# Side work of a state-space stage at other units, and two layer normalisations in rounds

## The diff under test

In the passes, the unit after which a piece of side work is done:

| engine, work | before | after |
|---|---|---|
| ScalarE: copy of the output | 3 | 4 |
| ScalarE: copies of z | 4, 5 | 5, 6 |
| ScalarE: Silu of z | 15 | 7 |
| ScalarE: copies of xi (4) | 6, 7, 8, 9 | 8, 9, 10, 10 |
| ScalarE: Silu of xc | 10 | 11 |
| ScalarE: copies of xp | 12 | 13 |
| TensorE: dt (4) | 11 | 12, 13 |
| ScalarE: copies of dt (4) | 13, 14 | 15, 17 |
| ScalarE: Exp, Ln of the softplus | 16, 17 | 18, 19 |
| VectorE: sum of the softplus | 19, 20 | 20, 21 |
| GpSimd: delta * xc | 23, 25 | 24, 26 |
| ScalarE: columns of the next layer | 24 | 27 |
| taps of the next layer (3 times) | VectorE, 26 | GpSimd, 13 |

The store and the replication of delta, of delta * xc and of B and C are issued in another order. Both layer normalisations work in four rounds of four tiles; the second one is part of the block before it, where the addition to x goes from GpSimd to VectorE. The tables of the passes lie where attention had a window tile, so that their loads are issued in that block too.

```diff
-def layer_norm(nc, whole, tag, x, xn, columns, ident, loads, ahead=(), finish=None, pads=None):
+def layer_norm(nc, whole, d, x, xn, columns, ident, ahead):
...
         @block.sync
         def _(sp):
-            for dst, src in loads:
-                sp.dma_start(dst, src).then_inc(loaded, 16)
+            rows = d["x"].rearrange("(t p) c -> p t c", p=P)
+            for n in range(N):
+                sp.dma_start(x[:, four(n), :], rows[:, four(n), :]).then_inc(x_loaded[n], 16)
+            sp.dma_start(ident[:, :], d["ident"]).then_inc(id_loaded, 16)
             load_ahead(sp, ahead)
...
-            pool.tensor_tensor(rstd[:, :], var[:, :], power[:, :], ALU.pow).then_inc(rstd_done, 1)
+            for n in range(N):
+                pool.wait_ge(var_done, n + 1)
+                pool.tensor_tensor(rstd[:, four(n)], var[:, four(n)], power[:, four(n)], ALU.pow).then_inc(rstd_done, 1)
...
+            for n in range(N):
+                dve.wait_ge(x_loaded[n], 16)
+                for t in range(4 * n, 4 * n + 4):
+                    dve.bn_stats(stats[:, t, :], x[:, t, :]).then_inc(stats_done, 1)
+                for t in range(4 * n, 4 * n + 4):
+                    dve.wait_ge(stats_done, t + 1)
+                    dve.bn_aggr(mv[:, t, :], stats[:, t, :]).then_inc(mv_done, 1)
+                dve.wait_ge(mv_done, 4 * n + 4)
+                dve.tensor_scalar(var[:, four(n)], mv[:, four(n), 1], LN_EPS, None, ALU.add).then_inc(var_done, 1)
+                if n >= 2:
+                    normalised(n - 2)
+            for n in range(N - 2, N):
+                normalised(n)
...
-def project_and_mix(nc, whole, d, ident, o_all, x, mix_gate, w_proj, bias, loaded):
+def project_mix_normalise(nc, whole, ident, o_all, x, mix_gate, xn, columns, w_proj, bias, loaded, start_loads, pads):
...
-                pool.wait_ge(s["mul_done"], n + 1)
-                pool.tensor_tensor(x[:, tt, :], x[:, tt, :], mix[:, tt, :], ALU.add).then_inc(s["x_done"], 1)
+                pool.wait_ge(s["var_done"], n + 1)
+                pool.tensor_tensor(rstd[:, tt], var[:, tt], power[:, tt], ALU.pow).then_inc(s["rstd_done"], 1)
...
+                dve.tensor_tensor(x[:, tt, :], x[:, tt, :], mix[:, tt, :], ALU.add).then_inc(s["x_done"], 1)
...
             for n in range(N):
                 mixed(n)
+                if n >= 1:
+                    normalised(n - 1)
+            normalised(N - 1)
...
                 if K + 1 < PASSES:
-                    keep(K + 1)
-                    for sg in range(SG - 1):
-                        rep_states(K + 1, sg)
+                    store_states(sp, mb, K + 1)
+                    rep_states(K + 1, 0)
+                    store_delta(sp, mb, K + 1)
+                    rep_states(K + 1, 1)
+                    store_drive(sp, mb, K + 1)
                     for i in range((K + 1) * DG, (K + 1) * DG + RING_D):
                         rep_channels(i)
-                    rep_states(K + 1, SG - 1)
+                    for sg in range(2, SG):
+                        rep_states(K + 1, sg)
...
-                    if following and p == 11:
-                        for i in range(4):
-                            dt(K + 1, i)
+                    if following and 12 <= p < 14:
+                        dt(K + 1, 2 * (p - 12))
+                        dt(K + 1, 2 * (p - 12) + 1)
...
-                    if p == 3 and 0 < K < PASSES - 1:
+                    if p == 4 and 0 < K < PASSES - 1:
                         copy_out(K - 1, 0)
                         copy_out(K - 1, 1)
-                    if 4 <= p < 6:
-                        copy_z(K, 2 * (p - 4))
-                        copy_z(K, 2 * (p - 4) + 1)
-                    if p == 15:
+                    if 5 <= p < 7:
+                        copy_z(K, 2 * (p - 5))
+                        copy_z(K, 2 * (p - 5) + 1)
+                    if p == 7:
                         silu_z(K)
                     if following:
-                        if 6 <= p < 10:
-                            copy_xi(K + 1, p - 6)
+                        if 8 <= p < 10:
+                            copy_xi(K + 1, p - 8)
                         if p == 10:
+                            copy_xi(K + 1, 2)
+                            copy_xi(K + 1, 3)
+                        if p == 11:
                             silu_xc(K + 1)
-                        if p == 12:
+                        if p == 13:
                             copy_xp(K + 1, 0)
                             copy_xp(K + 1, 1)
-                        if 13 <= p < 15:
-                            copy_dt(K + 1, 2 * (p - 13))
-                            copy_dt(K + 1, 2 * (p - 13) + 1)
-                        if p == 16:
+                        if p in (15, 17):
+                            copy_dt(K + 1, p - 15)
+                            copy_dt(K + 1, p - 14)
+                        if p == 18:
                             soft_exp(K + 1)
-                        if p == 17:
+                        if p == 19:
                             soft_ln(K + 1)
...
+            def taps_of(l):
+
+                pool.wait_ge(w_loaded[l % 2], 48 * (l // 2 + 1))
+                pool.wait_ge(taps_loaded, 16 * (l + 1))
+                pool.tensor_tensor(w_conv[:, :, :], w_conv[:, :, :], w[:, l % 2, 0:INNER].unsqueeze(1).to_broadcast([P, TAPS, INNER]),
+                                  ALU.mult).then_inc(s["taps_ready"], 1)
+
             for U in range(PASSES * UNITS):
                 drive_of(U)
-                if U // UNITS + 1 < PASSES and U % UNITS in (23, 25):
-                    du_of(U // UNITS + 1, U % UNITS // 2 - 11)
+                if U % (BATCH * UNITS) == 13 and U // UNITS + 2 < PASSES:
+                    taps_of(U // (BATCH * UNITS) + 1)
+                if U // UNITS + 1 < PASSES and U % UNITS in (24, 26):
+                    du_of(U // UNITS + 1, U % UNITS // 2 - 12)
                 if U >= 2 and on_pool(U - 2):
                     weigh(U - 2)
...
-                    if following:
-                        if 19 <= p < 21:
-                            delta_of(K + 1, p - 19)
-                        if p == 26 and K % BATCH == 0 and K + 2 < PASSES:
-                            taps_of(K // BATCH + 1)
+                    if following and 20 <= p < 22:
+                        delta_of(K + 1, p - 20)
```

More of the change, by code:

```diff
@@ L1 @@
 import itertools
+import math
 from contextlib import ExitStack
@@ L60, in load_ahead @@
         sp.dma_start(dst, src).then_inc(loaded, 16)
-def layer_norm(nc, whole, tag, x, xn, columns, ident, loads, ahead=(), finish=None, pads=None):
-    loaded, stats_done, mv_done, var_done = (whole.sem(f"{tag}_{n}") for n in ("loaded", "stats_done", "mv_done", "var_done"))
-    rstd_done, norm_done, turned, copied, padded = (
-        whole.sem(f"{tag}_{n}") for n in ("rstd_done", "norm_done", "turned", "copied", "padded"))
+def layer_norm(nc, whole, d, x, xn, columns, ident, ahead):
+    N = TOK // HALF
+    x_loaded = [whole.sem(f"a_x_loaded{n}") for n in range(N)]
+    id_loaded, stats_done, mv_done, var_done, power_set = (
+        whole.sem("a_" + n) for n in ("id_loaded", "stats_done", "mv_done", "var_done", "power_set"))
+    rstd_done, norm_done, turned, copied = (whole.sem("a_" + n) for n in ("rstd_done", "norm_done", "turned", "copied"))
@@ L69, in layer_norm @@
     with ExitStack() as st:
         c = Core(nc, st)
[L71 to L76, removed]
+        stats = c.sb("a_stats", [P, TILES, 6])
+        mv = c.sb("a_mv", [P, TILES, 2])
+        var = c.sb("a_var", [P, TILES])
+        power = c.sb("a_power", [P, TILES])
@@ L83, in _ @@
             load_ahead(sp, ahead)
-            if finish:
-                finish(sp)
         @block.gpsimd
         def _(pool):
[L90 to L93, removed]
-            pool.tensor_tensor(rstd[:, :], var[:, :], power[:, :], ALU.pow).then_inc(rstd_done, 1)
+            pool.memset(power[:, :], -0.5).then_inc(power_set, 1)
+            pool.wait_ge(power_set, 1)
@@ L105, in _, with normalised @@
[L105 to L110, removed]
+            def normalised(n):
+                dve.wait_ge(rstd_done, n + 1)
+                for t in range(4 * n, 4 * n + 4):
+                    dve.tensor_scalar(xn[:, t, :], x[:, t, :], mv[:, t, 0:1], rstd[:, t:t + 1],
+                                      ALU.subtract, ALU.mult).then_inc(norm_done, 1)
@@ L112, in _ @@
+            for n in range(N - 2, N):
+                normalised(n)
         @block.tensor
         def _(pe):
-            if loads:
-                pe.wait_ge(loaded, 16 * len(loads))
+            pe.wait_ge(id_loaded, 16)
             for t in range(TILES):
@@ L121, in _ @@
         def _(act):
-            for n in range(TOK // HALF):
+            for n in range(N):
                 act.wait_ge(turned, 4 * (n + 1))
@@ L698, in project_and_mix @@
         prow = c.ps("d_prow", [P, 2, HALF])
+        stats = c.sb("n_stats", [P, TILES, 6])
```

(31 more changed lines are left out.)

74 lines of the change are left out of this document (39 added, 35 removed).

## What the kernel has to compute

```python
x = L0_attn_x                                    # (2, 1024, 128)
xn = _layernorm(x, axis=-1)
s = _L0_attn_ref(xn, ...)
g = _silu(_L0_ffn_ref(xn, ...))
x = x + s * g
xn = _layernorm(x, axis=-1)
s = _L1_attn_ref(xn, ...)                        # DEPTH = 4 of _mamba_layer
g = _silu(_L1_ffn_ref(xn, ...))                  # 15 experts, top 3, and a shared one
x = x + s * g

def _mamba_layer(x, in_w, cw, cb, xp_w, dtw, dtb, A_log, D, ow):
    xz = einsum('bld,ed->ble', x, in_w)
    xi, z = split(xz, 2)                         # 256 channels each
    xc = silu(causal_conv(xi, cw, 4 taps) + cb)
    dt, Bm, Cm = split(einsum('bld,ed->ble', xc, xp_w), [8, 24])
    delta = softplus(einsum('blr,dr->bld', dt, dtw) + dtb)
    # 16 states of each channel: h = exp(delta * A) * h + (delta * xc) * B;  y = sum(h * C) + xc * D
    y = _selective_scan(xc, delta, -exp(A_log), Bm, Cm, D) * silu(z)
    return einsum('bld,od->blo', y, ow)
```

## Baseline

| | before |
|---|---|
| time, median of 3 runs | 1835.26 us (1826.43 to 1837.32) |
| the profiled execution's own time | 1830.9 us |
| span of its profile | 1829.1 us |
| VectorE busy | 1362.9 us (75%) |
| TensorE busy (matmul) | 1292.8 us (71%) |
| GpSimd busy | 896.7 us (49%) |
| ScalarE busy | 888.5 us (49%) |
| VectorE scans of the passes (three groups) | 292.7 + 146.3 + 98.1 us, 2.29 us each |
| VectorE products with C (L1720) | 234.8 us in 192, 1.22 us each |
| the first drive of the passes begins at | 893.17 us |

### One profiled run, no edit

The page is one execution under the profiler, slowest core; times in us unless marked ns, Lnnn a source line. Parts: engine busy times, 40 slices in busy tenths (PEclk is TensorE's granted clock), DMA queues, the critical chain, the costliest instruction groups (busy, mean ns, idle before and its releaser), DMA issues.

```text
span 1829.1 us, 22494 instructions
## 1 busy us (share of the span) xinstructions
PE 1292.8 (71%) x7296; PEld 560.8 (31%) x7296; DVE 1362.9 (75%) x1764; ACT 888.5 (49%) x910; POOL 896.7 (49%) x483
## 2 busy tenths in 40 slices
PE   5669999999999699999772753727538265383433
PEld 2233333333335356777520211202102021020101
DVE  6586777777751412333689989899898998989997
ACT  2305655665666245223473473744737447365342
POOL 4420000000000202000487879888798887988985
PEclk9898999999999799999885776857658576685656
DMA  5540110120000001221122326224262242612420
GB/s 174 145 95 6 35 23 12 34 33 1 1 2 1 25 12 44 109 87 43 57 84 106 147 95 229 94 93 161 95 230 94 92 161 83 237 64 92 174 80 12
DMA packets 56669, 153.65 MB, mean 84 GB/s; under 512 B 8901, under 2 KB 16630, under 8 KB 56294
## 3 DMA queue, kind: packets, MB, share of 16 engines
q1 hardware_dynamic: 56602, 152.80, 25.2%
HBM read 127.80 MB, written 24.77 MB: 83 GB/s over the span
## 4 chain that ended last, share of the span: by engine, by line
DVE 14%; PE 10%; ACT 9%; issue 9%; POOL 8%; DMA 0%; SPq 0%; DVEq 0%; ACTq 0%; POOLq 0%
DVE m_decay L1700 9%; PE m_aside L1399 5%; POOL xn L1624 4%; ACT m_decay L1580 3%; DVE early L1700 3%; POOL early L1624 2%; DVE m_prod L1720 2%; PE m_aside L1434 1%; ACT L1580 1%; POOL m_soft L1640 1%; PE m_y L1457 1%; POOL m_prod L1634 1%; PE m_y L1467 1%; PE m_aside L1407 1%; ACT m_soft L1552 1%
## 5 line engine op out<-in xcount | busy, mean ns | idle before, releaser
L1624 POOL TENSOR_TENSOR xn<-m_du_rep,m_b_rep 128x1024 f32<-128x1024 f32 x171 | 410.7, 2414 | 216.7 <-POOLq L814 174.3
L1467 PE MATMUL m_y<-m_prod,m_ysel 128*32 128x512 f32 x1024 | 205.8, 947 | 363.9 <-DVE m_prod L1720 363.9
L1580 ACT ACTIVATE m_decay<-m_delta_rep,m_neg_a 128x1024 f32<-128x1024 f32 x256 | 285.0, 1117 | 337.4 <-DVE m_prod L1720 298.7
L636 ACT ACTIVATE c_probs<-c_pst 128x1024 f32<-128x1024 f32 x256 | 262.2, 1024 | 167.3 <-PE c_pst L525 167.2
L1700 DVE TENSOR_TENSOR_SCAN m_decay<-m_decay,xn 128x1024 f32<-128x1024 f32 x128 | 292.7, 2287 | 24.4 <-ACT m_decay L1580 21.7
L1720 DVE TENSOR_TENSOR m_prod<-m_decay,m_c_rep 128x1024 f32<-128x1024 f32 x192 | 234.8, 1223 | 26.1 <-PE m_y L1467 7.2
L665 DVE CUSTOM_DVE_ANT_0 c_junk<-c_pmax,c_window 128x512 bf16<-128x512 f32 x256 | 177.1, 692 | 92.8 <-PE c_pmax L478 84.3
L1624 POOL TENSOR_TENSOR early<-m_du_rep,m_b_rep 128x1024 f32<-128x1024 f32 x85 | 205.4, 2416 | 21.5 <-DVE m_decay L1700 17.4
L478 PE MATMUL c_pmax<-c_kpack,c_qpack 114*128 (+1 forms) x512 | 195.5, 388 | 23.5 <-DVE c_mx L665 16.4
L1467 PEld LDWEIGHTS m_y<-m_prod,m_ysel 128*32 128x32 f32 x1024 | 35.8, 147 | 526.1 <-DVE m_prod L1720 401.0
L1056 DVE SCALAR_TENSOR_TENSOR gate<-e_py,e_gates,gate 128x128 f32<-128x128 f32 x256 | 72.1, 345 | 157.8 <-PE e_py L887 157.8
(11 more groups left out here) (183 smaller groups left out, 1590.9 us busy)
## 6 DMA issues: line engine op xcount, KB each, us to landing
m_delta_rep<-delta_scr SPq DMA_DIRECT2D x64, 512.0 KB, 6.2
m_du_rep<-du_scr SPq DMA_DIRECT2D x64, 512.0 KB, 7.0
m_b_rep<-bc_scr SPq DMA_DIRECT2D x32, 512.0 KB, 5.2
m_c_rep<-bc_scr SPq DMA_DIRECT2D x32, 512.0 KB, 5.9
delta_scr<-m_delta SPq DMA_DIRECT2D x16, 512.0 KB, 2.6
du_scr<-m_soft SPq DMA_DIRECT2D x16, 512.0 KB, 3.0
c_qpack<-parts_scr SPq DMA_DIRECT2D x72, 64.0 KB
c_kpack<-parts_scr SPq DMA_DIRECT2D x72, 64.0 KB
```

Source lines behind the costliest of these rows:

```text
L636: act.activation(probs[:, j % 8, :], pst[:, j % 2, :], ACT.Exp).then_inc(s["exp_done"], 1)
L1467: mm = pe.matmul(y[D_PER * j:D_PER * (j + 1), cut(n)], ysel[:, :], prod[:, (QUADS * Q + j) % RING_P, cut(n)], start=False, stop=True, skip ...
L1580: act.activation(decay[:, U % 2, :], delta_rep[:, r, :], ACT.Exp, scale=neg_a[:, K // BATCH % 2, p:p + 1]).then_inc(s["exp_done"], 1)
L1624: pool.tensor_tensor(drive[U % 3], du_rep[:, r, :], b_rep[:, sg, :], ALU.mult).then_inc(s["drive_done"], 1)
```

## Forecast, written ahead of the run

VectorE was taken to pace the state-space passes, idling mostly for ScalarE's decays. Terms 14 (side work spread) + 3.5 (taps) + 6 (normalisations), about 23 us, took 1835 to 1812 us; range 1797 to 1834 us.

## Timing with the edit

The kernel now needs 2.7% less time.

The kernel after takes 1786.55 us (median of 4 runs, 1783.03 to 1787.28) against 1836.29 us for the kernel before beside it (1826.43 to 1841.93): ratio 0.9731, 95% interval 0.9687 to 0.9775. It is 49.7 us faster; 23 us were forecast, and the range ended at 1797 us. One run of the kernel before, beside the second group of experiments, was in a slower state of the chip and is left out of the medians.

The account below looks back on a forecast made before the run.

Parts of the forecast that it names:

- What bounds the passes: State-space passes: VectorE sets the pace, and most of its idle time there ends with a decay of ScalarE.
- "About a third" of the 44 us of waits for a decay, 14 us: State-space passes: spreading side work removes about a third of VectorE's decay waits, 2 us in each of 7 passes.
- Why the places help: ScalarE in the passes: input copies waiting for TensorE, and neighbouring Silu, Exp and Ln, hold the next decay back.
- Taps at 1.2 us each, 3.5 us: Tap product leaves VectorE three times, 1.2 us each, so 3.5 us; expected to fit on GpSimd at 2.34 us.
- The normalisations at 6 us (4 and 2): Layer normalisations in rounds: loads, power and a block boundary overlap, 4 us at the first, 2 us at the second.
- The way to the other side: Passes: VectorE waits 4 us each for product buffers, GpSimd at the tap load; only normalisations' 6 us kept, about 1845 us.

## Looking back

### Why the prediction was right in its direction and wrong in its size

The kernel became 49.7 us faster by the medians, 44.4 us between the two profiled executions. The main cause is that in the seven state-space passes that prepare a following one, VectorE no longer stands idle for decays that ScalarE made late because side work stood ahead of them: its waits for a decay fell from 44.0 to 8.1 us, and with what came back as waits for a product buffer the new places were worth 34.2 us, by the unit lengths of the two traces. With only the later side work put back (dt, copies of xp and dt, Silu of z, Exp, Ln, the softplus sums), the passes were 27.3 us longer and the kernel took 1814.5 us; with only the earlier part back (copies of the output, of z and xi, Silu of xc), 7.0 us longer. A second part, 10.4 us in the traces, comes from the three tap products that left VectorE; moved alone in the kernel before they gave 9.6 us in the passes.

**What bounds the passes: right.** VectorE paces them, and ScalarE's decays end most of its waits. In the last pass, which has no next inputs to prepare, both kernels take 103.5 us.

**"About a third" of the 44 us of waits for a decay, 14 us: the step that failed.** This was the forecast's term for the new places: 2 us in each of 7 passes. The waits fell by 35.9 us, to 8.1. I had allowed a third for fear of what comes back on TensorE. It did come back, but small: the 7.2 us of waits for a product buffer in unit 14 went, 12.1 us came in unit 10, and in all they grew from 7.2 to 12.6 us. Net the new places were worth 34.2 us, 20 us more than the term.

**Why the places help: half right.** The forecast named two reasons: copies that wait for TensorE, and Silu, Exp and Ln in neighbouring units. Both were seen, each undone alone in the kernel after: the copies of xp one unit earlier cost 13.2 us in the passes, and the Silu of z back beside the copies of dt, Exp and Ln cost 8.9 us. But the second is no reason by itself: with the rest of the later work put back, taking the Silu out of that row made the passes 11.8 us longer. The forecast did not speak of the place that matters most, which is on TensorE: with only its four dt products put back ahead of the state sums, the kernel took 1841.2 us, as slow as before. They then wait for banks that ScalarE clears four units later, and the sums wait behind them. So the moves are not separate gains: TensorE's place for dt and ScalarE's place for its copies fit each other, in the kernel before as in the kernel after, and a mixture of both can be worse than either (820.7 us in the seven passes, against 813.3 before and 768.7 after).

**Taps at 1.2 us each, 3.5 us: mis-sized by three.** The price was that of a product with C, which has an input in PSUM. The tap product has both inputs in SBUF and stood where GpSimd ran without a gap; it took 7.96, 3.34 and 2.98 us, and without it the passes were 9.6 us shorter. That GpSimd would find room was right: it took 6.4 us for the three and waited 1.2 us for a load, once.

**The normalisations at 6 us (4 and 2): the mechanism and both sizes right, but a loss behind them was left out.** In eight traces with the rounds the projections of q, k and v start 3.2 to 4.6 us earlier than in three without, and the block with the second normalisation is 1.7 us shorter. But the experts' first 32 matmuls take 6.98 us in all eight and 4.54 to 4.57 us in the three, so that 2.0 to 2.9 us are lost before the first scan, and about 2 us were left in the two main traces. There the granted clock over these matmuls was 0.50 (1.2 GHz) after; before, it was 1.00 (2.4 GHz) for 2 us and 0.62 behind. Before, TensorE came out of 13.4 us of idleness, worked through 16 transposes in 4.32 us, and the clock rose behind them. After, it did four transposes in 1.11 us, waited 3.34 us for VectorE, did eight in 2.36 us, and the clock stayed at 0.50. That this rhythm is the reason was not tried.

**The way to the other side** named the right places, the product buffers and the tap load, at 4 us a pass; the waits for product buffers grew by 0.8 us a pass, and GpSimd waited 1.2 us for the load, once. Its own sum does not come out: 4 us in 7 passes less 6 us for the normalisations gives 1835 + 28 - 6 = 1857 us, where it says 1845. The order of the loads, of which the forecast said nothing, changes nothing: with the old order put back the kernel took 1785.5 us.

### What to carry to other kernels

Where engines take side work between units in a fixed order, check each piece against what stands behind it in its own queue. A piece that waits for another engine belongs behind the urgent work of its unit, and two engines that hand pieces back and forth must be moved together. Compare the length of every unit between two traces: the sums per unit showed where 44.6 us went, which the list of waits and the busy shares didn't. But don't add up what single moves cost when undone: a mixture of old and new places has waits of its own. Price a VectorE operation by one with the same operand places, and look at what GpSimd does at that moment.

### What the runs showed of the hardware that was not expected

- A VectorE product with two SBUF inputs that started behind a GpSimd instruction was held up by it: all six tap products on VectorE in two traces ended 1.1 us after a GpSimd instruction (two of them at 996.92 and 970.44 us). One let three GpSimd instructions pass that followed each other without a gap (7.96 us); the other five came in after one (2.3 to 3.34 us). The trace counts this time as busy and not as a wait.
- It works the other way too: where VectorE's product with two SBUF inputs started first, it took 1.20 us (14 softplus sums in the kernel before), and GpSimd's instruction took 3.2 to 3.3 us instead of 2.35.
- A change ahead of matmuls can make them slower: the same 32 small matmuls took 6.98 us in all eight traces with the normalisation in rounds, whether they started at 605 or at 615 us, and 4.54 to 4.57 us in the three with it in one piece. The granted clock over them was 0.50 in the eight, and 1.00 and then 0.60 to 0.65 in the three.
